# Perceiver block on one core: value chunks kept on chip, keys split in place, weights loaded later

**Trace summary.** One profiled execution on the slowest core, in us unless ns is written; L12 is line 12 of the kernel. 1 busy time (PEld: TensorE's weight loads), 2 busy tenths in 40 slices (PEclk: granted clock), 3 DMA queues, 4 the chain that ended last, 5 costly groups with the idle time before them and its releaser, 6 DMA issues.

```text
span 135.3 us, 2296 instructions
## 1 busy us (share of the span) xinstructions
PE 117.3 (87%) x832; PEld 89.0 (66%) x832; DVE 80.3 (59%) x215; ACT 65.1 (48%) x149; POOL 52.7 (39%) x67
## 2 busy tenths in 40 slices
PE   5999999789439969679799799999999898699982
PEld 5887787576429969669699675555567577434540
DVE  0887889884566163662672647989776579410312
ACT  3485877519652463363231338989690220414100
POOL 2579999900099064195410679500000330300000
PEclk9999999999996899999999999999999999999999
DMA  4997459989804404300599998300000000000002
GB/s 138 310 413 301 155 177 362 485 368 465 285 35 157 155 7 155 122 33 0 169 445 412 508 419 378 155 5 0 0 5 2 0 0 0 5 0 0 0 5 78
DMA packets 3755, 22.70 MB, mean 168 GB/s; under 512 B 544, under 2 KB 800, under 8 KB 3232
## 3 DMA queue, kind: packets, MB, share of 16 engines
q1 hardware_dynamic: 3744, 22.55, 43.2%
HBM read 22.29 MB, written 0.26 MB: 167 GB/s over the span
## 4 chain that ended last, share of the span: by engine, by line
PE 41%; DVE 26%; DMA 11%; ACT 8%; issue 6%; POOL 6%; POOLq 0%
DMA v_in<-ctx_v 6%; ACT aprobs L736 6%; DVE v_lo L482 6%; PE bank L1009 5%; PE bank L837 4%; POOL v_hi L403 4%; DMA k_in<-ctx_t 3%; PE bank L839 3%; PE bank L838 3%; PE bank L1024 3%; PE bank L927 3%; PE bank L910 2%; PE bank L809 2%; DVE p_lo L498 2%; PE bank L880 2%
## 5 line engine op out<-in xcount | busy, mean ns | idle before, releaser
L837 PE MATMUL bank<-v_hi,p_hi 128*128 128x258 f32 x64 | 20.1, 314 | 7.9 <-DVE p_lo L498 7.9
L396 POOL TENSOR_SCALAR bias<-rel 128x384 f32<-128x384 f32 x16 | 25.1, 1569 | 1.1
L482 DVE TENSOR_TENSOR v_lo<-v_in,v_hi 128x1024 fp32r<-128x1024 f32 x8 | 10.4, 1295 | 14.8 <-POOL v_hi L403 14.8
L837 PEld LDWEIGHTS bank<-v_hi,p_hi 128*128 128x128 f32 x64 | 12.6, 197 | 9.4 <-DVE p_lo L498 9.4
L839 PE MATMUL bank<-v_hi,p_lo 128*128 128x258 f32 x64 | 18.6, 291 | 0.0
L838 PE MATMUL bank<-v_lo,p_hi 128*128 128x256 f32 x64 | 18.5, 289 | 0.0
L685 ACT ACTIVATE p_hi<-bank 128x512 fp32r<-128x512 f32 x16 | 9.5, 594 | 18.1 <-PE bank L827 18.1
L403 POOL CAST v_hi<-v_in 128x1024 fp32r<-128x1024 f32 x8 | 8.3, 1041 | 22.0 <-DMA v_in<-ctx_v 11.3
L360 POOL TENSOR_TENSOR rstd<-vareps,power 128x1 f32<-128x1 f32 x6 | 3.4, 572 | 31.5 <-DVE vareps L450 31.4
L736 ACT ACTIVATE aprobs<-biased,nmax 128x128 f32<-128x128 f32 (+1 forms) x32 | 14.1, 442 | 1.7 <-DVE nmax L554 1.7
L796 PE MATMUL bank<-ident 128*128 128x128 f32 x80 | 12.7, 320 | 1.7 <-POOL ident L354 1.6
(11 more groups left out here) (118 smaller groups left out, 210.3 us busy)
## 6 DMA issues: line engine op xcount, KB each, us to landing
k_in<-ctx_t SPq DMA_DIRECT2D x8, 512.0 KB, 4.0
v_in<-ctx_v SPq DMA_DIRECT2D x8, 512.0 KB, 3.8
wup_lo<-w_up SPq DMA_DIRECT2D x1, 4096.0 KB, 15.2
wdn_sb<-w_down SPq DMA_DIRECT2D x2, 2048.0 KB, 10.9
wup_hi<-w_up SPq DMA_DIRECT2D x1, 4096.0 KB, 18.8
wqkv_sb<-w_qkv SPq DMA_DIRECT2D x1, 768.0 KB, 5.3
x_sb<-x_in SPq DMA_DIRECT2D x1, 256.0 KB, 2.8
wproj_sb<-w_proj SPq DMA_DIRECT2D x1, 256.0 KB, 5.5
```

The costliest lines, as they stand in the source:

```text
L396: nc.gpsimd.tensor_scalar(bias[:, h], rel[:, :], SLOPES[h], None, ALU.mult).then_inc(bias_ready, 1)
L482: nc.vector.tensor_tensor(v_lo[:, i % VB], v_in[:, i % 2], v_hi[:, i % VB, :, 0:C].bitcast(FP32), ALU.subtract).then_inc(v_lo_ready, 1)
L837: nc.tensor.matmul(hi, p_hi[:, h % PB, n], v_hi[:, i % VB, n], start=(i == 0 and n == 0), stop=False)
```

**Old kernel.**

| | us |
|---|---|
| median of 3 runs | 138.52 (138.32 to 138.58) |
| the profiled execution | 137.18 |
| its span, first to last instruction | 135.3 |
| TensorE busy | 117.3 (87%) |
| VectorE busy | 80.3 (59%) |
| ScalarE busy | 65.1 (48%) |
| GpSimd busy | 52.7 (39%) |
| mean granted TensorE clock | 0.987 of full speed |

**Task.**

```
scores = jnp.einsum('bqd,bkd->bqk', query, value)
distribution = jax.nn.softmax(scores, axis=-1)
attention = jnp.einsum('bqk,bkd->bqd', distribution, value)
x = x + attention(layernorm(x), ctx_1024)
```

**Modification.**

- v_in gets eight slots and v_lo is written over it; v_hi gets eight slots. No value copy waits for a slot any more. This region is the one of wup_lo.
- Raw keys and k_lo share one ring, k_lo written over the raw keys; KB becomes 4. A key transfer therefore waits until the second block's scores of the chunk four before it are done, and ScalarE's k_hi has no wait of its own for that.
- A score tile multiplies high by high, then low queries by high keys, then high queries by low keys, and waits for each operand only there (scores_of). The three warm-up matmuls before the scores go.
- SP: four key chunks, then key chunk i and value chunk i - 4 in turn, the other four value chunks, the small weights; the down weights wait for the scores alone, wup_hi comes next as before, and wup_lo last, behind all value products.
- GpSimd makes v_lo of the first three chunks itself (POOL_V_LO), and its bias heads are spread differently: four first, then two behind each of the later copies.
- S_TILES takes three tiles of block 0, then three of block 1, at the end instead of two and two; the lists of ScalarE, VectorE and TensorE are rewritten there, and from the third value tile on TensorE transposes three tiles ahead.

```diff
-S_TILES = [(i, b) for i in range(NCH - 2) for b in range(TB)] + [(i, b) for b in range(TB) for i in (NCH - 2, NCH - 1)]
+S_TILES = [(i, b) for i in range(NCH - 3) for b in range(TB)] + [(i, b) for b in range(TB) for i in range(NCH - 3, NCH)]
-SB, PB, KB, VB = 4, 3, 3, 4
+SB, PB, KB = 4, 3, 4
+POOL_V_LO = 3
...
+        v_in = at("v_in", [P, NCH, NT, C], up_first)
+        v_lo = at("v_lo", [P, NCH, NT, C], up_first, FP32R)
...
+        k_in = at("k_in", [P, KB, KC, CH], down)
+        k_lo = at("k_lo", [P, KB, KC, CH], down, FP32R)
...
-            for i in range(2):
+            for i in range(KB, NCH):
+                sync.wait_ge(scores_in_psum, S_AT[i - KB, 1] + 1)
+                sync.dma_start(k_in[:, i % KB], ctx_t[i]).then_inc(k_loaded[i % KB], 16)
+                sync.dma_start(v_in[:, i - KB], ctx_v[i - KB]).then_inc(v_loaded[i - KB], 16)
+            for i in range(NCH - KB, NCH):
                 sync.dma_start(v_in[:, i], ctx_v[i]).then_inc(v_loaded[i], 16)
...
             sync.dma_start(wup_hi[:, :, :, :, :], w_up[:, 4:8]).then_inc(wup_loaded[1], 16)
+            sync.wait_ge(values_ready, TB * NCH)
+            sync.dma_start(wup_lo[:, :, :, :, :], w_up[:, 0:4]).then_inc(wup_loaded[0], 16)
...
+            def split_v_lo(i):
+                pool.wait_ge(v_hi_ready, i + 1)
+                nc.gpsimd.tensor_tensor(v_lo[:, i], v_in[:, i], v_hi[:, i, :, 0:C].bitcast(FP32),
+                                        ALU.subtract).then_inc(v_lo_ready, 1)
             pool.wait_ge(rel_ready, 2)
-            for i in range(2):
+            bias_heads(0, 2 * POOL_V_LO - 2)
+            for i in range(POOL_V_LO):
                 split_v_hi(i)
-            bias_heads(0, 10)
-            for i in range(2, NCH):
+                split_v_lo(i)
+            for i in range(POOL_V_LO, NCH):
                 split_v_hi(i)
-                bias_heads(8 + i, 9 + i)
+                bias_heads(2 * i - 2, 2 * i)
+            bias_heads(2 * NCH - 2, NH)
...
+            for i in range(NCH - 3, NCH):
+                if i < NCH - 1:
+                    split_k_lo(i + 1)
+                chunk_max(i, 0)
             row_max(0)
+            chunk_max(NCH - 3, 1)
+            lo_of(*P_TILES[0])
             chunk_max(NCH - 2, 1)
-            split_v_lo(1)
             chunk_max(NCH - 1, 1)
             row_max(1)
+            lo_of(*P_TILES[1])
+            lo_of(*P_TILES[2])
+            for i in range(POOL_V_LO, NCH):
+                split_v_lo(i)
+                for h in (2 * i - 3, 2 * i - 2):
+                    lo_of(*P_TILES[h])
...
+            for i in range(NCH - 3):
+                keep_scores(i, 0)
                 split_k_hi(i + 2)
-                for b in range(TB):
-                    keep_scores(i, b)
+                keep_scores(i, 1)
+            keep_scores(NCH - 3, 0)
+            split_k_hi(NCH - 1)
             keep_scores(NCH - 2, 0)
             keep_scores(NCH - 1, 0)
             exps(*P_TILES[0])
+            keep_scores(NCH - 3, 1)
             exps(*P_TILES[1])
+            hi_of(*P_TILES[0])
             keep_scores(NCH - 2, 1)
+            keep_scores(NCH - 1, 1)
+            hi_of(*P_TILES[1])
             exps(*P_TILES[2])
+            exps(*P_TILES[3])
+            for h in range(2, TB * NCH):
+                hi_of(*P_TILES[h])
                 if h + 2 < TB * NCH:
                     exps(*P_TILES[h + 2])
...
+                for k in range(KC):
+                    nc.tensor.matmul(s, q_hi[:, k, cols], k_hi[:, i % KB, k], start=(k == 0), stop=False)
+                if i == 0:
+                    pe.wait_ge(q_lo_ready, b + 1)
+                for k in range(KC):
+                    nc.tensor.matmul(s, q_lo[:, k, cols], k_hi[:, i % KB, k], start=False, stop=False)
+                for k in range(KC):
+                    pe.wait_ge(k_lo_ready, KC * i + k + 1)
+                    last = nc.tensor.matmul(s, q_hi[:, k, cols], k_lo[:, i % KB, k], start=False, stop=(k == KC - 1))
...
+            for i, b in S_TILES[:-1]:
+                scores_of(i, b)
             transpose_of(*P_TILES[0])
+            scores_of(*S_TILES[-1])
+            transpose_of(*P_TILES[1])
             for h in range(TB * NCH):
                 values_of(*P_TILES[h])
+                if h < 2:
+                    transpose_of(*P_TILES[h + 2])
+                if h == 2:
+                    transpose_of(*P_TILES[4])
+                if 2 <= h and h + 3 < TB * NCH:
+                    transpose_of(*P_TILES[h + 3])
```

More of the change, by code:

```diff
@@ L123, in build @@
         wdn_sb = at("wdn_sb", [P, E, KH, C], down)
[L124 to L138, removed]
+        k_in = at("k_in", [P, KB, KC, CH], down)
+        k_lo = at("k_lo", [P, KB, KC, CH], down, FP32R)
+        k_hi = at("k_hi", [P, KB, KC, CH], down + KB * KC * CH * 4, FP32R)
+        split_probs = region(2 * PB * CH)
+        p_hi = at("p_hi", [P, PB, NT, P], split_probs, FP32R)
+        p_lo = at("p_lo", [P, PB, NT, P], split_probs + PB * CH * 4, FP32R)
+        room = region(NCH * NT * (C + 2))
+        v_hi = at("v_hi", [P, NCH, NT, C + 2], room, FP32R)
         over_v_first = room
@@ L222, in build @@
         k_loaded = [sem(f"k_loaded{j}") for j in range(KB)]
-        v_loaded = [sem(f"v_loaded{j}") for j in range(2)]
+        v_loaded = [sem(f"v_loaded{j}") for j in range(NCH)]
         wqkv_loaded = sem("wqkv_loaded")
@@ L463, in _ @@
             dve.wait_ge(k_hi_ready, 1)
-            for k, ready in ((0, first_k_lo_ready), (1, k_lo_ready)):
+            for k in range(KC):
                 nc.vector.tensor_tensor(k_lo[:, 0, k], k_in[:, 0, k], k_hi[:, 0, k].bitcast(FP32),
-                                        ALU.subtract).then_inc(ready, 1)
+                                        ALU.subtract).then_inc(k_lo_ready, 1)
                 b = k
@@ L506, in add_attention @@
                                                     ALU.mult, ALU.add))
-            for i in range(NCH - 2):
+            for i in range(NCH - 3):
                 split_k_lo(i + 1)
@@ L511, in _ @@
                     chunk_max(i, b)
[L512 to L515, removed]
+            for i in range(NCH - 3, NCH):
+                if i < NCH - 1:
+                    split_k_lo(i + 1)
+                chunk_max(i, 0)
             row_max(0)
+            chunk_max(NCH - 3, 1)
+            lo_of(*P_TILES[0])
             chunk_max(NCH - 2, 1)
-            split_v_lo(1)
             chunk_max(NCH - 1, 1)
             row_max(1)
[L521 to L528, removed]
+            lo_of(*P_TILES[1])
[4 more added lines that the diff above has]
+                    lo_of(*P_TILES[h])
+            lo_of(*P_TILES[TB * NCH - 3])
+            lo_of(*P_TILES[TB * NCH - 2])
+            add_attention(0)
+            norm_stats(0)
+            lo_of(*P_TILES[TB * NCH - 1])
             norm_apply(1, 0)
@@ L808, in scores_half @@
                 s = s_bank[n % SB][:, :]
[L809 to L817, removed]
+                pe.wait_ge(k_hi_ready, i + 1)
+                if i == 0:
+                    pe.wait_ge(q_hi_ready, b + 1)
                 if n >= SB:
                     pe.wait_ge(scores_kept_s, n - SB + 1)
+                for k in range(KC):
+                    nc.tensor.matmul(s, q_hi[:, k, cols], k_hi[:, i % KB, k], start=(k == 0), stop=False)
+                if i == 0:
+                    pe.wait_ge(q_lo_ready, b + 1)
+                for k in range(KC):
+                    nc.tensor.matmul(s, q_lo[:, k, cols], k_hi[:, i % KB, k], start=False, stop=False)
+                for k in range(KC):
+                    pe.wait_ge(k_lo_ready, KC * i + k + 1)
+                    last = nc.tensor.matmul(s, q_hi[:, k, cols], k_lo[:, i % KB, k], start=False, stop=(k == KC - 1))
+                last.then_inc(scores_in_psum, 1)
             def transpose_of(i, b):
@@ L836, in values_of @@
                 for n in range(NT):
[L837 to L839 removed]
+                    nc.tensor.matmul(hi, p_hi[:, h % PB, n], v_hi[:, i, n], start=(i == 0 and n == 0), stop=False)
+                    nc.tensor.matmul(lo, p_hi[:, h % PB, n], v_lo[:, i, n], start=False, stop=False)
+                    last = nc.tensor.matmul(hi, p_lo[:, h % PB, n], v_hi[:, i, n], start=False,
                                             stop=(i == NCH - 1 and n == NT - 1))
                 last.then_inc(values_ready, 1)
[L844 to L855, removed]
+            for i, b in S_TILES[:-1]:
+                scores_of(i, b)
             transpose_of(*P_TILES[0])
[L857 removed]
+            scores_of(*S_TILES[-1])
+            transpose_of(*P_TILES[1])
             pe.wait_ge(v_ones_ready, 2)
[L859 to L862 removed]
             for h in range(TB * NCH):
                 values_of(*P_TILES[h])
[L865 to L866 removed]
+                if h == 0:
+                    pe.wait_ge(scores_kept_s, S_AT[NCH - 1, 0] + 1)
+                if h < 2:
[4 more added lines that the diff above has]
+                    transpose_of(*P_TILES[h + 3])
```

32 lines of the change are left out of this document (7 added, 25 removed).

**After the run.** The kernel now needs 7.4% less time.

The changed kernel takes 129.18 us in the median (127.27 to 131.39), the kernel before 138.42 in the same series: a ratio of 0.926, with an interval from 0.914 to 0.938. That is faster and inside the range forecast (124.9 to 129.4), but 3.0 us above the forecast of 126.2; it lies at the price of rival 1, 129.2.

The account below looks back on a forecast made before the run. TensorE is busiest, its value stage stretched to 38.1 us by waits behind late value transfers. Start 31.4 + 29.8 + 0.4 = 61.6 instead of 73.9, so 138.52 - 12.3 = 126.2 us; range 124.9 to 129.4.

Parts of the forecast that it names:

- rival 1: Scores: k_lo late behind GpSimd's three subtractions; TensorE loses up to 6 us, 3 on average, total 129.2; chance 0.13.
- Rival 3: Seam: the clock falls as before while TensorE waits there; 1.7 us back, total 127.9; chance 0.07.
- if k_lo is much over 1.4: Sign that the prediction is wrong: VectorE's making of k_lo takes much over 1.4 us.
- Pieces of 29.8 us: Value stage: 16 x 1.52, 14 groups of transposes at 0.36, and one norm transposition of about 0.4 us.
- a hold of 0.4: Value stage: exponentials of tiles 2 and 3 behind two score copies hold the next transposes by about 0.4 us.
- since both came from the late transfers: Value stage: old stalls (6.0 us inside it) and clock dip (1.7 us) leave together, having one cause.
- That cover hides all of it: GpSimd's third value subtraction, done at 26.1 (29.2 at the upper bound), is needed only at about 35.7, so costs nothing.
- Unknown GpSimd cost changes nothing within its bounds: GpSimd's 128x1024 subtraction, taken as 2.6 us, leaves the forecast unchanged anywhere from 1.04 to 2.6 + 1.04.
- The seam: Last score tiles, three per block: k_lo(6) costs 0.7 us and k_lo(7) 0.4; value products start at 31.4.
- rival 2: Key ring: transfers landing in 6.3 instead of 4.0 us miss their slots; 2 to 5 us, total 128 to 131; chance 0.10.
- rival 4: GpSimd's wide subtraction many times dearer than its half; above 9.9 us each the kernel is slower than before; chance 0.03.
- the prediction's 0.2%: Total time: a difference of 0.2% is about what a measurement here can tell from none.

Follow-up runs that it names:

- memset run: Changed kernel with GpSimd's three subtractions replaced by three memsets of the same 128x1024 tiles, which read nothing: 125.58 us.
- the twelve heads: Changed kernel with GpSimd making twelve bias heads first, then the same three pairs of copy and subtraction: 127.85 us.
- gap version: Changed kernel, but GpSimd makes eleven bias heads first and subtracts chunks 1 and 2; VectorE subtracts chunk 0 behind block 0's maximum: 125.4 us.

**Why the prediction was right in its sign and 3 us short.**

**What the range owes to the rivals.** The measured 129.18 lies outside the forecast's own range (125.3 to 127.6). It is inside the wide one because that had been stretched for rivals 1 and 3, which had chances of 0.13 and 0.07. The sign named beforehand, "if k_lo is much over 1.4", came true: 2.8 to 3.2. That the median falls on rival 1's 129.2 is in part luck, since that price was half of a worst case.

**The value stage was right in its length.** Pieces of 29.8 us plus a hold of 0.4; measured 29.8, without a wait on p_lo. Its account of the old stalls was not: it had put stalls and dip down to one cause ("since both came from the late transfers"), but the slots' wait alone, put back with early transfers, costs 5.7. The list of waits of the kernel before had a line that says so:

```profile
POOL v_hi L403 <- PE bank L839: 10.7, 4, 3.4
```

Behind these four copies stand four of the six waits on p_lo, 3.7 of the 6.0 us inside the stage. The sum came out right because the change took both causes away.

**The failed step is the cover of GpSimd's subtractions.** The prediction asked only when the third one is needed, found it done long before, and concluded "That cover hides all of it". The time of one subtraction was within its bounds (1.04 to 3.64): 2.19 to 2.21 us each, under the 2.6 taken, the third over at 27.0 against 26.1 forecast. But a subtraction holds VectorE's k_lo, which is on the path, for as long as it still runs. The bound written into rival 1, a k_lo losing a whole subtraction, is nearly what happened, three times (1.55, 1.94 and 1.91 us), and TensorE lost 4.4 us on it where the forecast had 1.1. The forecast chose the row in which VectorE lost 0.3 beside a bias head; that row was of an instruction with 384 elements a partition, and it was no guide for one with 1024. The same holds for its "Unknown GpSimd cost changes nothing within its bounds". The page "SBUF — State Buffer" of the Trainium skill, section "Who interferes with whom", had it right: the later of the two waits until the earlier ends, and a GpSimd instruction that only writes does not count. The memset run and the two orders of start agree with it. The bias heads do not: neither the 0.3 nor the twelve heads beside k_lo of 1.22.

**The clock.** Rival 3 came along with it: the wait of 2.6 us was followed by the lower level in both profiles of the changed kernel, worth up to 1.7 us. But the run with the slots' wait had much the same waits on k_lo (4.9 us, the longest 2.58) and kept 1.00, so the dip is not bound to follow. Its first product came at 35.65, 0.9 earlier with 0.5 more of waits, so against that run the dip cost about 1.4. The versions without the long waits show 1.00 in the scores in their profiles. Together 3.3 (4.4 less 1.1) and 1.7 make 5.0 of the 5.2 us by which the first product was late, with 1.7 as the upper price.

**The seam** was sized a little too dear. In the runs with three tiles there and without GpSimd's subtractions in the way the waits on k_lo are 0.3 to 0.9 (1.1 forecast), and the first product comes at 30.4 to 30.9, ahead of the 31.0 to 31.8 forecast. Two of the prediction's times there are 0.2 short of their own steps: tile 10 ends at 22.1, so tile 11 asks for k_lo at 23.0, not 22.8, and two tiles behind 25.9 end at 28.6, not 28.4. The bounds of its own range do not quite add up either: 126.2 less 0.8 is 125.4, and 126.2 plus 1.0 is 127.2, not 127.5.

**Start, refills, weights.** First score matmul at 6.67 (6.85). Keys landed in 3.3 / 4.1 / 7.1 us (shortest, median, longest) against 3.2 / 4.0 / 6.3, and no k_hi but the first waited for one: rival 2 did not occur. Nor did rival 4: a subtraction took 2.2 us, where it needed 9.9. Weights cost nothing: in every profile with the clock at 1.00 there, 61.4 us follow the end of the values, as before.

**What stays open.** In both profiles of the changed kernel, and in those of the memset and of the gap version, the clock also fell between 104 and 113 us, in the experts, and 1.5 to 1.7 us were lost there; in the other profiles, with the same instructions there, it did not. No run tells why. It is part of why executions of one version differ by 1.4 to 4.6 us, so steps of under 1 us could be read only in the traces; the prediction's 0.2% was the spread of three executions. Of the 5.4 us that the start of the values gained in the gap version, the traces give 1.35 to the seam and 0.4 to the warm-up; the key ring, the order of the products and the early value chunks were not tried one by one.

Of the versions that leave nothing out, the gap one has the lowest medians, 125.1 with and 125.4 without the warm-up, below both kernels.

**What to carry to other kernels.**

When work is moved to an engine that has time, ask not only when its result is due but whom it holds while it runs: here three subtractions of 2.2 us on GpSimd, each done long before its result was needed, cost TensorE 4.4 us of waits. Price such a clash by a row with the same number of elements and both inputs on chip, and where two rows disagree take the dearer one for work beside the critical path. Then order the lists so that the long pieces fall where the other engine waits anyway; short pieces (bias heads) cost it little.

**What the runs showed of the hardware that was not expected.**

GpSimd's 128x1024 subtraction takes 2.2 us, less than twice its 128x512 one (1.30). Twelve bias heads in a row cost VectorE's k_lo nothing in one run (1.22 each), and heads cost it at most 0.3 in others, but the twelve were themselves stretched from 1.17 to 1.38 on average (16.61 / 12). One GpSimd subtraction, by contrast, delayed a k_lo by all but about 0.14 us of what it still had to run (2.08 left and 1.94 lost, in the second pair of the changed kernel). Between these two instructions the one that started first kept its length, whichever engine it was on; between a k_lo and a head it did not.
